# Weight splits of the later attentions moved into the first one, and the row schedule of the streamed attentions redrawn

**Trace summary.** The page is one execution under the profiler, slowest core; times in us unless marked ns, Lnnn a source line. Parts: engine busy times, 40 slices in busy tenths (PEclk is TensorE's granted clock), DMA queues, the critical chain, the costliest instruction groups (busy, mean ns, idle before and its releaser), DMA issues. The chain is left out here.

```text
span 3316.8 us, 36567 instructions
## 1 busy us (share of the span) xinstructions
PE 2702.4 (81%) x11319; PEld 1708.5 (52%) x11319; DVE 1898.5 (57%) x3303; ACT 1208.7 (36%) x2586; POOL 984.4 (30%) x438
## 2 busy tenths in 40 slices
PE   7998797787787289999678888748678888789898
PEld 3554686544323156566365553336455553367565
DVE  3453675487665898985647774512347774534321
ACT  2111222355543597874114444211214444212111
POOL 2000000366713011010017776033217776032122
PEclk9988898878888599999788998879888998899999
DMA  9520122232200101010223221073423321021722
GB/s 325 163 75 22 70 76 101 76 111 63 77 1 29 38 14 51 26 51 13 87 61 106 76 52 36 1 255 73 136 62 101 80 54 36 14 92 48 261 55 47
DMA packets 122048, 258.08 MB, mean 78 GB/s; under 512 B 26656, under 2 KB 29729, under 8 KB 118561
## 3 DMA queue, kind: packets, MB, share of 16 engines
q1 hardware_dynamic: 104672, 218.70, 21.1%
q0 software_dynamic: 12864, 29.06, 3.7%
q10 hardware_dynamic: 4352, 8.39, 0.8%
HBM read 155.44 MB, written 47.39 MB: 61 GB/s over the span
## 5 line engine op out<-in xcount | busy, mean ns | idle before, releaser
L1768 POOL TENSOR_TENSOR L_attn_total<-L_attn_total,L_attn_probs 128x2048 f32<-128x2048 f32 x120 | 554.1, 4618 | 145.7 <-ACT L_attn_probs L1707 139.5
L1707 ACT ACTIVATE L_attn_probs<-L_attn_s_ps 128x512 f32<-128x512 f32 x512 | 290.6, 597 | 373.3 <-PE L_attn_s_ps L1588 366.1
L1813 DVE TENSOR_REDUCE L_attn_row_max<-L_attn_rows_ps 128x1 f32<-128x512 f32 x512 | 336.7, 682 | 151.3 <-PE L_attn_rows_ps L1568 146.1
L1588 PE MATMUL L_attn_s_ps<-L_attn_q_stack,L_attn_k_stack 98*128 98x512 f32 (+1 forms) x768 | 334.7, 468 | 106.9 <-ACT L_attn_probs L1707 76.7
L516 PE MATMUL L_ffn_hidden<-L_ffn_x_high,L_ffn_up_high 128*128 128x512 f32 x688 | 296.1, 430 | 100.6 <-DVE L_ffn_routes L432 53.4
L398 ACT ACTIVATE L_ffn_sums<-sims 128x128 f32<-128x128 f32 x1024 | 315.4, 390 | 46.8 <-DVE L_ffn_routes L418 26.4
L1588 PEld LDWEIGHTS L_attn_s_ps<-L_attn_q_stack,L_attn_k_stack 98*128 98x128 f32 (+1 forms) x768 | 154.6, 208 | 262.6 <-ACT L_attn_probs L1707 119.1
L516 PE MATMUL L_ffn_hidden<-L_ffn_x_low,L_ffn_up_high 128*128 128x512 f32 x688 | 272.9, 397 | 0.0
L1568 PE MATMUL L_attn_rows_ps<-L_attn_k_stack,L_attn_q_stack 96*128 96x512 f32 x512 | 217.4, 448 | 45.3 <-DVE L_attn_row_max L1813 43.0
L537 PE MATMUL L_ffn_y<-L_ffn_down_in,L_ffn_h 128*128 128x512 f32 x512 | 230.8, 596 | 2.0 <-DVE L_ffn_h L644 2.0
L1707 ACT ACTIVATE L_attn_probs<-L_attn_s_ps,keep_mask 128x512 f32<-128x512 f32 x256 | 182.9, 781 | 126.5 <-DVE L_attn_s_ps L1825 126.2
(11 more groups left out here) (297 smaller groups left out, 4700.6 us busy)
## 6 DMA issues: line engine op xcount, KB each, us to landing
L_attn_ctx<-ctx_parts SPq DMA_DIRECT2D x12, 2048.0 KB, 10.7
L_attn_k_stack<-L_attn_kh SPq DMA_DIRECT2D x384, 64.0 KB, 2.0
L_attn_abs_in<-in_L_ffn_w SPq DMA_DIRECT2D x12, 1024.0 KB, 10.0
L_attn_q_stack<-L_attn_qh SPq DMA_DIRECT2D x192, 64.0 KB, 2.0
L_attn_k_stack<-L_attn_kl SPq DMA_DIRECT2D x192, 64.0 KB, 2.0
L_ffn_x_slots<-L_attn_blank SPq DMA_DIRECT2D x46, 258.5 KB, 14.5
L_ffn_xg<-L_ffn_x_slots POOLq DMA_DIRECT2D x46, 258.5 KB, 4.8
L_ffn_up_all<-in_L_ffn_w SPq DMA_DIRECT2D x16, 704.0 KB, 13.8
```

Of the source, the lines that this page charges most:

```text
L1588: nc.tensor.matmul(s_ps[:, v % S_SLOTS, :], k_stack[0:depth, n % 2, h, kt * P:(kt + 1) * P], q_stack[0:depth, n % Q_SLOTS, h, :], start=Tr ...
L1707: nc.scalar.activation(probs[:, g % P_SLOTS, h, :], s_ps[:, v % S_SLOTS, :], ACT.Exp, **kinds).then_inc(exp_done, 1)
L1768: nc.gpsimd.tensor_tensor(total[:], first, probs[:, g % P_SLOTS], ALU.add).then_inc(added, 1)
L1813: nc.vector.tensor_reduce(row_max[:, hq, i:i + 1], rows_ps[:, r % R_SLOTS, :], AX_X, ALU.max, negate=True).then_inc(max_done, 1)
```

**Starting point.**

| what | value |
| --- | --- |
| median of 3 runs | 3316.87 us (3316.01 to 3318.28) |
| profiled execution: time, span | 3318.72 us, 3316.8 us |
| TensorE busy over the span | 2702.4 us (81%) |
| VectorE, ScalarE, GpSimd busy | 1898.5, 1208.7, 984.4 us |
| first attention, 100 to 300 us: TensorE, ScalarE busy | 178.3, 28.0 us of 200 |
| second attention, 640 to 860 us: TensorE, VectorE, ScalarE, GpSimd busy | 167.5, 166.6, 124.1, 161.4 us of 220 |
| third attention, 1800 to 2060 us: TensorE, VectorE busy | 221.7, 173.4 us of 260 |
| fourth attention, 2500 to 2830 us: TensorE, VectorE busy | 285.0, 211.0 us of 330 |
| stores of ctx_parts (512 KB each), 30 to 130 us: median from issue to landing | 9.7 us |

**Task.**

```python
# first attention (linear)
k_prime = relu(einsum('bhnd,fd->bhnf', k, Wkf)) * mask
kv = einsum('bhnf,bhne->bhfe', k_prime, v)
# second to fourth attention; in the second the scores are clipped to +-50 and keys masked
q = (layernorm(x) @ Wq.T + bq)        # in the third x and Wq are rounded to int8 steps first
k = ctx @ Wk.T + bk
v = ctx @ Wv.T + bv
probs = softmax(einsum('bhsd,bhtd->bhst', q, k) / sqrt(32))
out = einsum('bhst,bhtd->bhsd', probs, v) @ Wo.T + bo
```

**Patch.** The first attention gets a new guest: for each of 4 feature groups and each of the 3 later attentions it loads 128 x 1024 of key and value weights, ScalarE rounds them, GpSimd takes the remainder, and both parts are stored in DRAM (kv_parts). The later attentions load the finished parts straight into wk and wv, so the splits and the raw buffer there are gone. The parts of queries and keys are made from the product's bank into a ring of three stages; queries go to DRAM (q_parts) and come back stacked with 3 DMAs a set instead of 12. Rows now stand one at each unit: units 24 to 31 of set n take the first 8 rows of set n + 2, units 0 to 23 the other 24 rows of set n + 1; the join is at unit 24 (was 26), the turn at 26 (was 27). Values and keys alternate among the chunks.

```diff
+        self.wk, self.wv = sb("wk", [P, 2, DC * P], F32R), sb("wv", [P, 2, 2, DC * P], F32R)
+        self.biases_loaded, self.wk_loaded, self.wv_loaded = env.sem("biases_loaded"), env.sem("wk_loaded"), env.sem("wv_loaded")
...
+    def load_key_weights(self, env, sp, f):
+        sp.dma_start(self.wk[:].bitcast(F32), env.kv_parts[f, :, 0].bitcast(F32)).then_inc(self.wk_loaded, 16)
+
+    def load_value_weights(self, env, sp, pair):
+        for half in range(2):
+            sp.dma_start(self.wv[:, half].bitcast(F32), env.kv_parts[2 * pair + half, :, 1].bitcast(F32)).then_inc(
+                self.wv_loaded, 16)
...
-    SUMS_AT, TURN_AT, COPY_AT, PV_AT, PV_EVERY = 7, 27, 5, 2, 8
-    LAST_ROW = 25
-    QUERY_HIGH_AT, QUERY_LOW_AT = 9, 10
+    SUMS_AT, TURN_AT, COPY_AT, PV_AT, PV_EVERY = 7, 26, 5, 2, 8
+    JOIN_AT, EARLY_ROWS = 24, 8
+    STAGES = 3
...
-        return ("V", n // 2 + 1, n % 2 * 2 + number) if number < 2 else ("K", n + AHEAD, number - 2)
+        return ("K", n + AHEAD, number // 2) if number % 2 else ("V", n // 2 + 1, n % 2 * 2 + number // 2)
 
     def rows_at(n, u):
-        first = 1 if n else 5
-        if not less_max_rows or not first <= u <= LAST_ROW:
-            return range(0)
-        span = LAST_ROW - first + 1
-        return range((u - first) * ROWS // span, (u - first + 1) * ROWS // span)
+        if not less_max_rows:
+            return []
+        if u >= JOIN_AT:
+            return [(n + 2, u - JOIN_AT)] if n + 2 < SETS else []
+        if n + 1 == SETS:
+            return []
+        if n:
+            return [(n + 1, EARLY_ROWS + u)]
+        first = 5
+        return [(1, r) for r in range(max(u - first, 0) * ROWS // (JOIN_AT - first),
+                                      max(u - first + 1, 0) * ROWS // (JOIN_AT - first))]
...
-    SPLIT_AT = {(0, 3): ("k", 2)}
-    for n in range(SETS - 3):
-        if n % 2:
-            SPLIT_AT[n, 14], SPLIT_AT[n, 20] = ("v", n // 2 + 2, 0), ("v", n // 2 + 2, 1)
-            SPLITS += [SPLIT_AT[n, 14], SPLIT_AT[n, 20]]
-        SPLIT_AT[n, 27] = ("k", n + 3)
-        SPLITS.append(("k", n + 3))
-    split_place = {w: j for j, w in enumerate(SPLITS)}
-    FROM_TOTAL = 4
...
+    split_items = [item for item in place if item[0] in "QK"]
+    stage_of = {item: j % STAGES for j, item in enumerate(split_items)}
+    split_count = {item: j + 1 for j, item in enumerate(split_items)}
...
-        kh, kl = sb("kh", [P, HALF], F32R), sb("kl", [P, HALF], F32R)
-        qh, ql = sb("qh", [P, SEQ], F32R), sb("ql", [P, SEQ], F32R)
-        wk, wv = sb("wk", [P, 2, DC * P], F32R), sb("wv", [P, 2, DC * PAIR * P], F32R)
-        raw = sb("raw", [P, D])
+        stage = sb("stage", [P, STAGES, 2, HALF], F32R)
+        wk, wv = parts.wk, parts.wv
...
+                def store_queries(b, f):
+                    sp.wait_ge(product_free, place["Q", b, f] + 1)
+                    sp.dma_start(env.q_parts[b * FG + f].bitcast(F32),
+                                 stage[:, stage_of["Q", b, f]].bitcast(F32)).then_inc(
+                                     query_stored[b * FG + f], 16)
 
                 def stack_queries(n):
-                    sp.wait_ge(query_low, n + 1)
+                    sp.wait_ge(query_stored[n], 16)
                     if n >= Q_SLOTS:
                         sp.wait_ge(scores_done, UNITS * (n - Q_SLOTS + 1))
-                    for h in range(HG):
-                        for r, part in enumerate((qh, qh, ql)):
-                            sp.dma_start(q_stack[HD * r:HD * (r + 1), n % Q_SLOTS, h, :].bitcast(F32),
-                                         part[HD * h:HD * (h + 1), :].bitcast(F32)).then_inc(stacked_q[h], 16)
+                    for r, part in enumerate((0, 0, 1)):
+                        sp.dma_start(q_stack[HD * r:HD * (r + 1), n % Q_SLOTS].bitcast(F32),
+                                     env.q_parts[n, :, part, :].rearrange("(h d) s -> d h s", d=HD).bitcast(F32)).then_inc(
+                                         stacked_q[n % Q_SLOTS], 16)
...
-                        for r, part in enumerate((kh, kl, kh)):
+                        for r, part in enumerate((0, 1, 0)):
                             sp.dma_start(k_stack[HD * r:HD * (r + 1), n % 2, h, i * HALF:(i + 1) * HALF].bitcast(F32),
-                                         part[HD * h:HD * (h + 1), :].bitcast(F32)).then_inc(stacked[h], 16)
+                                         stage[HD * h:HD * (h + 1), stage_of["K", n, i], part, :].bitcast(F32)).then_inc(
+                                             stacked[n % 2][i][h], 16)
...
+                def next_key_weights(n):
+                    sp.wait_ge(product_done, place["K", n - 1, KH - 1] + 1)
+                    parts.load_key_weights(env, sp, n % FG)
+
+                def next_value_weights(pair):
+                    sp.wait_ge(product_done, place["V", pair - 1, V_ITEMS - 1] + 1)
+                    parts.load_value_weights(env, sp, pair % (FG // PAIR))
...
-                        if n + 1 < SETS:
-                            for r in rows_at(n, u):
-                                row(n + 1, r)
+                        for of, r in rows_at(n, u):
+                            row(of, r)
...
-                def high_split(w):
-                    at = split_place[w]
-                    to, of = split_of(w)
-                    if at < FROM_TOTAL:
-                        act.wait_ge(parts.first_loaded, 16 * FROM_TOTAL)
-                    else:
-                        act.wait_ge(raw_loaded, 16 * (at - FROM_TOTAL + 1))
-                    if w[1]:
-                        before = ("K", w[1] - 1, KH - 1) if w[0] == "k" else ("V", w[1] - 1, V_ITEMS - 1)
-                        act.wait_ge(product_done, place[before] + 1)
-                    nc.scalar.copy(to[:, 0, :], of).then_inc(split_high, 1)
-
-                def high_queries(n):
-                    act.wait_ge(product_free, place["Q", n // FG, n % FG] + 1)
-                    if n:
-                        for h in range(HG):
-                            act.wait_ge(stacked_q[h], STACK * n)
-                    nc.scalar.copy(qh[:], queries_of(n)).then_inc(query_high, 1)
-
-                def high_keys(n, i):
-                    act.wait_ge(product_done, place["K", n, i] + 1)
-                    if n or i:
-                        for h in range(HG):
-                            act.wait_ge(stacked[h], STACK * (KH * n + i))
-                    nc.scalar.activation(kh[:], bank(("K", n, i)), ACT.Identity, bias=bk[:, n % FG:n % FG + 1]).then_inc(key_high, 1)
+                def high_part(item):
+                    act.wait_ge(product_done, place[item] + 1)
+                    at = split_count[item] - 1
+                    if at >= STAGES:
+                        kind, a, b = split_items[at - STAGES]
+                        if kind == "Q":
+                            act.wait_ge(query_stored[a * FG + b], 16)
+                        else:
+                            for h in range(HG):
+                                act.wait_ge(stacked[a % 2][b][h], STACK * (a // 2 + 1))
+                    nc.scalar.activation(stage[:, stage_of[item], 0, :], bank(item), ACT.Identity, bias=bias_of(item)).then_inc(
+                        split_high, 1)
...
-                def low_split(w):
-                    to, of = split_of(w)
-                    dve.wait_ge(split_high, split_place[w] + 1)
-                    nc.vector.tensor_tensor(to[:, 1, :], of, to[:, 0, :].bitcast(F32), ALU.subtract).then_inc(split_low, 1)
-
-                def queries(b, f):
-                    dve.wait_ge(product_done, place["Q", b, f] + 1)
-                    nc.vector.tensor_scalar(aT[:, f, b * SEQ:(b + 1) * SEQ], bank(("Q", b, f)), bq[:, f:f + 1], None,
-                                            ALU.add).then_inc(product_free, 1)
-
-                def low_queries(n):
-                    dve.wait_ge(query_high, n + 1)
-                    nc.vector.tensor_tensor(ql[:], queries_of(n), qh[:].bitcast(F32), ALU.subtract).then_inc(query_low, 1)
-
-                def low_keys(n, i):
-                    dve.wait_ge(key_high, key_splits["K", n, i] + 1)
-                    nc.vector.scalar_tensor_tensor(kl[:], bank(("K", n, i)), bk[:, n % FG:n % FG + 1], kh[:].bitcast(F32),
-                                                   ALU.add, ALU.subtract).then_inc(product_free, 1)
+                def low_part(item):
+                    dve.wait_ge(split_high, split_count[item])
+                    nc.vector.scalar_tensor_tensor(stage[:, stage_of[item], 1, :], bank(item), bias_of(item),
+                                                   stage[:, stage_of[item], 0, :].bitcast(F32), ALU.add, ALU.subtract).then_inc(
+                                                       product_free, 1)
...
+                    if r == 0 and n:
+                        dve.wait_ge(joined, n)
...
-                        if less_max_rows and u == LAST_ROW + 1 and n + 1 < SETS:
```

(89 more changed lines are left out.)

143 lines of the change are left out of this document (56 added, 87 removed).

**Effect.** Run time went down by 3.6%.

The changed kernel takes 3197.32 us (median of 4 runs, 3191.67 to 3208.55) against 3317.57 us before (3316.01 to 3318.48). The ratio is 0.9642, with a 95% interval of 0.9616 to 0.9669: 120 us or 3.6% faster. The prediction had 3240 us and a range of 3200 to 3285 us, so the time lies just under the range.

A forecast was written before the change was run, and what follows sets the result against it. TensorE was taken to bound the third and fourth attention, GpSimd's adds to be the longest chain in the second. Terms of 60 + 22 + 6 - 11 = 77 us less gave 3240 us, range 3200 to 3285 us.

The forecast's parts named there:

- Join and turn earlier, no second row in a unit, no splits: Third and fourth attention: TensorE's waits for maxima, exponentials, fold and join, 53.6 us in the fourth, shrink; 30 us off each.
- TensorE's own work stays and gives a floor: Third and fourth attention: TensorE, busy 285.0 of 330 us in the fourth, keeps its work time; only waits go.
- 22 us less in the second attention: Second attention: without VectorE splits of about 4 us and with keys not waiting for one stage, 22 us less.
- The chain that the prediction gave: Second attention: GpSimd's adds, busy 161.4 of 220 us, wait 56.7 us for exponentials, which wait 87.5 us for clipped scores.
- The starts give 6 us in all: Starts of the three later attentions: first splits go, queries gain a trip through DRAM; 6 us less in all.
- The first attention pays 11 us: First attention: ScalarE also copies weights twelve times, waits for loads and for context stores landing in 9.7 us; 11 us more.
- The way to end slower: First attention: late loads hold TensorE 5 us at twelve weight pieces, plus new waits at set starts; 3330 us, slower 0.07.

**Why the prediction had the direction right and the size too small.**

The kernel gained 120 us where 77 were forecast, and fell out of the range by 3 us. The forecast was a sum of four terms. By the traces of the two kernels they measured as follows; the "sets" of an attention run from its first to its last score, its "start" from its first query product to its first score.

| term | forecast, us | measured, us |
| --- | --- | --- |
| sets of the third and fourth attention | 60 less | 90.3 less |
| sets of the second | 22 less | 30.8 less |
| starts of the three | 6 less | 22.8 less |
| first attention | 11 more | 20.0 more |

**The main cause.** The largest gain lies in the sets of the third and fourth attention, and what made it possible is that VectorE no longer splits weights there. Such an operation reads two inputs in SBUF, and when it met an add of probabilities on GpSimd it took about 4.3 us and not 0.7. TensorE's rows, the score products whose maxima VectorE takes, stood behind it. Ten such operations that change no value, put back into the changed kernel at the old places, took 25.1 us of VectorE and made the sets of the fourth attention 25.4 us longer; twenty took 67.8 us and made them 71.0 us longer. In the kernel before, the operations of this kind took 42.5 us in these sets (22.1 and 14.9 us of weight splits, 5.5 us of query splits). A straight line between the two runs gives 44 us for that, an estimate, and the sets did get 45.5 us shorter. The line has the size right, but not the make-up: it gives 29 us of idle time of TensorE and 15 us of busy time, and the measured 45.5 us were 20.5 and 25.0 us. So that 44 comes so near 45.5 is in part luck, as the next point also shows.

**Join and turn earlier, no second row in a unit, no splits: 30 us off each of the two attentions.** The new row schedule is worth 24.7 us of the fourth attention's sets, but only with VectorE free. With the old row schedule put back, the changed kernel took 3238.83 us and not 3197.32. The new schedule alone, in the kernel before, gave 3321.78 us against 3317.57, no gain: TensorE's waits for fold and join went, 16.2 to 1.0 us in these sets, and its wait for maxima rose from 20.2 to 37.4 us. The prediction named both causes and added the waits as if each could be taken off by itself. They don't add: with the old rows, the rest of the change is worth 20.8 us in these sets, with the new rows 47.7 us. That rest also holds the new order of chunks, values and keys in turn. With one stage in place of three, the old order made these sets 11.7 us longer; the prediction gave the order no term.

**TensorE's own work stays and gives a floor.** This step failed, and it is the largest miss. The busy time of TensorE for the same 1528 products of the fourth attention's sets fell from 308.7 to 283.7 us, as its granted clock rose from 0.90 to 0.94, and in the third attention from 312.6 to 286.1 us (0.88 to 0.93). In the second it fell from 268.6 to 250.6 us (0.82 to 0.85). That is 69.5 us, more than half of what the kernel gained, for which the forecast had nothing. The time that TensorE was busy at its lower clock level fell from 64.2 to 18.4 us in the fourth attention's sets, which at twice the speed saves 22.9 of the 25.0 us there. The removed waits themselves gave less than forecast: idle time in the sets of the third and fourth attention fell by 18.3 and 20.5 us, 38.8 us and not 60, as in the fourth three waits of about 9 us each stayed or came (the fold, key weights from DRAM, GpSimd's sums). The two misses pull opposite ways. Without the clock the traces add up to about 54 us less, an estimate (123.5 minus 69.5), so that the forecast came within 3 us of its range was luck. The profile of before held the sign: granted clocks of 0.82, 0.88 and 0.90 in these sets.

**22 us less in the second attention, from VectorE's splits and from keys that no longer wait for one stage.** Its sets got 30.8 us shorter, 18.0 us of it TensorE's faster products. Both causes named are needed together. Twenty VectorE operations put back cost 5.8 us there. One stage with the old order of chunks, where the key chunks follow each other, cost nothing: 311.0 us against 320.8 us in the changed kernel. Both together gave 347.9 us, near the 351.6 us of before, with 54.4 us of such operations where the kernel before had 52.0 us. VectorE, which clips the scores in this attention, has slack for either, not for both. The chain that the prediction gave did not hold: it called GpSimd's adds the longest, 161.4 of 220 us, while TensorE was busy 167.5 us and VectorE 166.6 us in the same window, and the exponentials' wait for clipped scores, which was to shrink, was 126.2 us before and 129.9 us after. What shrank is TensorE's wait for exponentials, 49.5 to 16.9 us before its scores.

**The starts give 6 us in all.** They gave 22.8 us (1.0, 9.3 and 12.5 us). They need the three stages: with one, the starts take 56 us more than with three, and each is longer than in the kernel before. With three, the trip of the queries through DRAM lengthened none of them.

**The first attention pays 11 us.** It paid 20.0 us, nearly all in the first pass of its loop. The term was right in kind. Before the loop, ScalarE now waits until the last store of context parts has landed, 10.9 us after its issue, and then spends 3.6 us on issuing a weight load. So it stood still for 16.9 us before it evicted a product, TensorE stalled for 17.3 us, and TensorE's granted clock in the next 6 us was 0.59. The prediction took one landing of 9.7 us; it left out the issue and the clock. With the 46 stores that clear the token slots issued after the loop's loads, a store of context parts landed after a median of 3.9 us and not 9.4, the stall was gone, and the first product of the output came at 300.1 us and not 317.1. In five other runs that keep the early clearing stores it came at 312.4 to 318.1 us. So the stores of the context parts were late because the DMA was full.

**The way to end slower**, loads that hold TensorE at each of the twelve weight pieces, was not met: behind the first pass the loop kept the pace of before, and in the run with the late clearing stores its last pass began 0.2 us later than in the kernel before.

What stays open: the run with twenty operations puts them in pairs, which the kernel before did not, so the 44 us is a line between two points and not a run of its own. The casts of weights on ScalarE were not put back by themselves. The order of chunks was never changed alone, with three stages in place, and in the second attention one stage and the old order were not told apart once VectorE has its operations back.

**What to carry to other kernels.**

Look for an engine that has idle time and is still late: VectorE was busy 63% of the fourth attention's sets, and ten operations of about 4 us at the wrong moment held TensorE up. A better order of work (rows one a unit) shows nothing until such a hold is gone, so try a schedule again after each change of what stands in its way. Where a stage runs at a granted clock below 1, a removed wait can also give back clock. Price it beside the wait: in the sets of the fourth attention it was 25.0 us beside 20.5 us of idle time. The two do not keep one ratio, as ten operations put back cost 12.0 us of idle time and 13.4 us of busy time, and twenty 53.5 and 17.5 us.

**What the runs showed of the hardware.**

- A VectorE operation of 128 x 512 with both inputs in SBUF took 0.68 us with GpSimd idle and, in the fourth attention, up to 4.32 us while GpSimd added 128 x 2048 elements (4.6 us an add). As the second of a pair it took up to 4.93 us. The maxima, which read PSUM, stayed at a mean of 0.69 us. The Trainium skill, page "SBUF — State Buffer", section "Who interferes with whom", says that a VectorE instruction with two SBUF inputs contends with a GpSimd instruction that reads SBUF, and that issue order decides who blocks. By that rule, the trace agrees: the one that came 0.77 us after the add began took 4.30 us and ended 0.55 us after the add.
- In the run with ten such operations TensorE stood still for 4.22 us and then had a granted clock of 0.50, its 1.2 GHz level, over the next 4.6 us; the window before had 1.00, its 2.4 GHz level. The page "TensorE: Matmul & The Clock Gate" of the Trainium skill, Part 1, says that activity is what releases the throttle. The trace agrees: after the stall in the first attention of the changed kernel the clock was 0.59 over 6 us of work and 1.00 over the next 10 us. Over the whole sets of the fourth attention the clock was 0.94 with 34 us of idle time (the changed kernel), 0.91 with 46 us (ten operations put back), 0.90 with 55 us (the kernel before), and 0.86 with 88 us (twenty put back).
- A 512 KB store took a median of 9.4 us to land while 46 clearing stores of 258.5 KB shared the DMA, and 3.9 us with these stores issued later (16 stores in each trace).
